# A vision tower's patch embedding: the folded weights by ten matmuls on channel partitions, and x loaded ahead of the large weights

## The chip, the cores and the metric

The kernel runs on the 8 NeuronCores of one Trainium2 chip. Each core computes one of the eight images with the same program; the cores exchange nothing. The time is the device time of the slowest core, in microseconds (us). Engines: PE is TensorE (PEld is its load of stationary weights), DVE is VectorE, ACT is ScalarE, POOL is GpSimd, SP is SyncE, which here only issues DMAs.

## The reference

```python
# tokenizer: patches of 16 steps, stride 8, per vertex; rfft, real and imaginary parts times W
xp = jnp.pad(x, ((0, 0), (0, 0), (0, 8), (0, 0)), mode='edge')          # x (8, 64, 128, 64)
xf = jnp.fft.rfft(patches, axis=-2, norm='ortho')                       # 9 frequencies
x_emb = jnp.concatenate([xf.real..., xf.imag...], -1) @ W.T             # W (64, 2*9*64)
h = concat([cls_tok, x_emb])                                            # 1025 tokens of 64
h = h + retention(layernorm(h))                                         # RoPE, decay mask
h = h + moe(layernorm(h))                                               # 16 experts, top 2
h = h + linear_attention(layernorm(h))
h = h + product_key_memory_attention(layernorm(h))
```

The real Fourier transform is linear, so transform and embedding together are one matrix over (channel, time step in the patch). The kernel computes that matrix (the "folded weights") on the chip from W and a table of cosines and sines, and multiplies x by it.

## The kernel before

All eight cores run `front` (tokenizer, retention, mixture of experts, linear attention), then `memory` and `attention` (the product-key layer). Each engine has its own instruction list, written by hand in a `@block` function, and waits on semaphores; there is no scheduler. Tokens are 9 tiles of 114, in 3 chunks of 342. fp32 matmuls run in two passes, so that 16 matmuls show as 32 operations of PE.

The start of `front` in order:

- SP issues the loads: the table `dft` (18 x 16), the tokenizer's weights `wsp` (18 rows of 16 KB), then three weight matrices to be split into a rounded and a rest part (`to_split`: w1, wqpk, wq, each loaded twice, into partitions 0 to 63 and 64 to 127 of the second half of the tile `kept_sb_table`), then x in four parts `xt[:, r]` of 544 KB, r being the step within half a stride.
- POOL issues the small constants `first_in` (identity, wqk, wv, rope, decay, edge), the class token, then 17 loads named `later` and 7 in `keep["loads"]`.
- PE folds (L305): eight matmuls with 18 rows and 16 columns of stationary data and 512 moving columns each, into partitions 0 to 15. DVE (L585) and ACT (L473) copy the results to `fold`.
- The folded weights stand there with the time step on partitions, while the embedding needs (odd or even step, channel) on partitions. So SP stores `fold` to DRAM (L262), waits for that, and loads it back rearranged as `gw` (L265).
- PE embeds (L314): 16 matmuls, for each half of the 1024 tokens all eight (r, j), accumulated in `psB`. It waits for `s_gw` (the reloaded weights) and for each `s_x[r]`. ACT copies each half to `hT` (L479), PE turns it (L325), DVE copies it to `hin` (L595) and takes the first norm.
- Between its copies of the fold and those of the embedding ACT rounds the three weights (L476) once all six loads are in; DVE subtracts (L593) to get the rests `w1_lo`, `wqpk_lo`, `wq_lo`.
- After the first norm: PE transposes (L340), ACT copies to `xT` (L469), PE computes q and k (L352) and v (L356), DVE rotates (L604 from PSUM, then L609 and L610 from SBUF, L611 scales), ACT copies v (L483), PE transposes q and k (L331).

The mixture of experts (L399, L400, L408) needs the split w1, the q and k of `memory` the other two.

## Time and profile before

| | us |
|---|---|
| median of 3 runs | 1018.74 (1016.97 to 1041.53) |
| the profiled execution | 1008.29 |
| span of its slowest core, core 5 | 1006.3 |
| PE busy in the span | 822.9 (82%) |
| DVE busy | 739.0 (73%) |
| ACT busy | 585.5 (58%) |
| POOL busy | 446.3 (44%) |

The span runs from the first to the last instruction of the core; 2 us lie around it. A share of busy time is a mean over very different stages; for a change in the first 60 us the timeline of that stretch has to be read.

### The profile page before, as it was taken

How to read it: one execution, taken by the hardware profiler on the slowest of the kernel's cores; microseconds unless marked ns; L12 is line 12 of the kernel's file. 1: busy time of each engine (PE TensorE's matmuls, PEld its weight loads, DVE VectorE, ACT ScalarE, POOL GpSimd, SP SyncE). 2: the span in 40 equal slices, each digit the busy share in tenths (PEclk: the TensorE clock that was granted, in tenths of full speed). 3: DMA queues.
4: the chain of work that ended last, by engine and by line, in shares of the span. 5: the costliest groups of instructions: out<-in, count | busy, mean ns of one | idle time of the engine just before them, and what ended most of it. 6: DMA issues, size and time to landing. Idle time of an engine off the chain costs nothing. (4 is left out here: it accounts for less than half of the span.)

```text
span 1006.3 us, 13454 instructions; the slowest of 8 cores (937.5 to 1006.3 us)
## 1 busy us (share of the span) xinstructions
PE 822.9 (82%) x4032; PEld 568.0 (56%) x4032; DVE 739.0 (73%) x2350; ACT 585.5 (58%) x1477; POOL 446.3 (44%) x426
## 2 busy tenths in 40 slices
PE   5477999677788779887877988877987978898896
PEld 0156999355455445444444544544554657777775
DVE  2045325767969978997897899889776757787786
ACT  2021544255547667656666775655766757777775
POOL 6000333100276876776587678758766210211110
PEclk9965566669999989999999999999999989999999
...
GB/s 209 180 1 1 1 2 1 0 1 1 84 40 36 113 38 34 31 114 36 32 29 124 32 31 35 121 29 30 38 35 38 12 1 1 1 1 2 1 2 11
DMA packets 24081, 38.43 MB, mean 38 GB/s; under 512 B 16348, under 2 KB 18176, under 8 KB 23080
## 3 DMA queue, kind: packets, MB, share of 16 engines
...
## 5 line engine op out<-in xcount | busy, mean ns | idle before, releaser
L1096 PE MATMUL memory_psKV<-memory_sb_ww,kept_sb_table 128*128 128x342 f32 x1152 | 394.3, 466 | 8.9 <-ACT memory_sb_kvT L1136 8.4
L985 POOL DMA_INDIRECT memory_sb_fetched<-in_rows_dram,memory_sb_f_index x288 | 335.4, 1165 | 146.8 <-DVE memory_sb_ww L1440 84.4
L1440 DVE SCALAR_TENSOR_TENSOR memory_sb_ww<-memory_psS,memory_sb_ww 128x684 f32<-128x684 f32 x288 | 247.0, 861 | 84.4 <-ACT memory_sb_ww L1207 58.1
L1207 ACT ACTIVATE memory_sb_ww<-memory_psS 128x684 f32<-128x684 f32 x288 | 213.2, 743 | 144.8 <-PE memory_psS L1043 113.7
L1096 PEld LDWEIGHTS memory_psKV<-memory_sb_ww,kept_sb_table 128*128 128x128 f32 x1152 | 213.0, 196 | 88.3 <-ACT memory_sb_kvT L1136 12.9
L1043 PE MATMUL memory_psS<-memory_sb_stack,kept_sb_sel 128*128 128x342 f16 x576 | 135.2, 318 | 75.4 <-DVE memory_sb_ww L1440 71.8
L1043 PEld LDWEIGHTS memory_psS<-memory_sb_stack,kept_sb_sel 128*128 128x128 f16 x576 | 46.5, 99 | 157.3 <-DVE memory_sb_ww L1440 103.1
L1170 ACT ACTIVATE memory_sb_fetched<-memory_sb_fetched,memory_sb_f_weight 114x128 f32<-114x128 f32 x288 | 100.6, 405 | 6.0 <-DMA memory_sb_fetched<-in_rows_dram,memory_sb_f_index 5.9
L1713 ACT CAST attn_sb_ex_hi<-attn_psB 114x342 fp32r<-114x342 f32 x144 | 58.1, 408 | 45.3 <-PE attn_psB L1656 44.0
L289 POOL TENSOR_TENSOR front_sb_hin<-front_sb_hin,kept_sb_table 114x192 f32<-114x192 f32 x40 | 24.4, 610 | 132.8 <-DVE kept_sb_table L705 131.7
L1733 DVE TENSOR_TENSOR attn_sb_ex_lo<-attn_psB,attn_sb_ex_hi 114x342 fp32r<-114x342 f32 x144 | 63.3, 452 | 26.7 <-ACT attn_sb_ex_hi L1713 24.4
L967 POOL TENSOR_TENSOR memory_sb_f_most<-memory_sb_f_wide,memory_sb_f_rows 114x864 f32<-114x864 f16 x18 | 34.9, 1940 | 77.1 <-DVE memory_sb_f_wide L1385 76.4
L1605 POOL TENSOR_TENSOR attn_sb_y<-attn_sb_y,attn_sb_yh 114x192 f32<-114x192 f32 x21 | 12.5, 595 | 121.5 <-DVE attn_sb_yh L1776 121.5
L1692 ACT ACTIVATE attn_sb_pb<-attn_psR,attn_sb_nm 114x456 f32<-114x456 f32 (+3 forms) x120 | 65.0, 556 | 1.2 <-DVE attn_sb_nm L1756 1.1
L1668 PE MATMUL attn_psO<-attn_sb_ex_hi,attn_sb_v 114*128 114x342 f32 x144 | 54.4, 379 | 9.4 <-ACT attn_sb_oT L1719 9.1
L1656 PE MATMUL attn_psB<-kept_sb_ident,attn_sb_pb 114*114 114x114 f32 x360 | 58.8, 261 | 0.6 <-DVE attn_sb_ex_lo L1733 0.6
L408 PEld LDWEIGHTS front_psB<-front_sb_w,front_sb_xt 128*114 128x114 f32 x288 | 57.1, 277 | 0.7 <-issue 0.4
L408 PE MATMUL front_psB<-front_sb_w,front_sb_xt 128*114 128x64 f32 x288 | 53.9, 349 | 0.4 <-DVE kept_sb_table L705 0.3
L1644 PE MATMUL attn_psR<-kept_sb_k2s,attn_sb_q_hi 128*114 128x456 f32 (+3 forms) x120 | 44.8, 377 | 7.1 <-ACT attn_sb_pb L1692 7.1
L1758 DVE TENSOR_REDUCE attn_sb_mx<-attn_psR 114x1 f32<-114x456 f32 (+3 forms) x88 | 44.7, 529 | 2.3 <-PE attn_psR L1647 0.6
L497 ACT ACTIVATE front_sb_xt<-front_psA,front_sb_b 128x342 f32<-128x342 f32 x48 | 26.2, 546 | 31.8 <-PE front_psA L400 31.7
L1656 PEld LDWEIGHTS attn_psB<-kept_sb_ident,attn_sb_pb 114*114 114x114 f32 x360 | 41.3, 136 | 4.3 <-DVE attn_sb_ex_lo L1733 0.8
...
## 6 DMA issues: line engine op xcount, KB each, us to landing
...
front_sb_xt<-in_x_dram SPq DMA_DIRECT2D x4, 544.0 KB, 20.7
...
kept_sb_table<-in_wq_dram SPq DMA_DIRECT2D x2, 256.0 KB, 12.6
front_sb_w<-in_w_dram POOLq DMA_DIRECT2D x1, 512.0 KB, 12.5
...
```

Of the source, the lines that this page charges most:

```text
L408: mm = pe.matmul(psB[0:P, k % NU, ti * D:(ti + 1) * D], hid[:, k % HID, cols_of(ti)], w2[:, k % NE, :], start=True, stop=True)
L985: v.indirect_dma_start(fetched[0:P, n % 2, k, :], None, t["rows"], bass.IndirectOffsetOnAxis(f_index[:, g % 2, ti, k:k + 1], 0)).then_inc( ...
L1043: mm = pe.matmul(psS[:, first_bank(m) + k, 0:C3], sel[:, (kt // 8) % 2, kt % 8, :], stack[:, s % 2, kt // 8, :], start=True, stop=True)
L1096: mm = pe.matmul(psKV[:, 0:C3], tab[:, h % 2, kt, :], ww[:, m % WW, k, :], start=(kt == 0), stop=(kt == KT - 1))
L1170: ins = act.mul(fetched[0:P, n % 2, k, :], fetched[0:P, n % 2, k, :], f_weight[:, g % 2, ti, k:k + 1])
L1207: act.activation(ww[:, m % WW, :, :], bank(m), ACT.Exp).then_inc(s_exp, 1)
L1440: v.scalar_tensor_tensor(ww[:, m % WW, :, :], bank(m), -SHIFT, ww[:, m % WW, :, :], ALU.is_ge, ALU.mult).then_inc(s_weight, 1)
L1656: mm = pe.transpose(psB[0:P, slot[unit] % TURNS, k * P:(k + 1) * P], pb[:, n % 2, k, j * P:(j + 1) * P], ident[0:P, 0:P])
L1668: pe.matmul(psO[:, cols], values, ex_hi[:, at % NEX, cols], start=(j == 0), stop=False)
L1692: act.activation(pb[:, grp[h, g] % 2, i % 3, kc * WIDE * P:kc * WIDE * P + cols], psR[0:P, ring["row", h, i, kc] % RING, 0:cols], ACT.Exp, ...
L1713: act.copy(ex_hi[:, at % NEX, cols], psB[0:P, slot[unit] % TURNS, cols]).then_inc(s_ex_hi, 1)
L1733: v.tensor_tensor(ex_lo[:, at % NEX, cols], psB[0:P, slot[unit] % TURNS, cols], ex_hi[:, at % NEX, cols].bitcast(F32), ALU.subtract).then_ ...
```

## The change

- On the host the tokenizer's weights are laid out as 10 groups of 7 output features: a row is (feature within the group, one of the 18 real and imaginary parts), 126 rows, a column a channel. The table becomes block-diagonal: 7 copies of 18 x 16, 126 x 112.
- SP loads the table (55 KB) and the weights twice, side by side (`wsp[:, n, 0, :]` and `wsp[:, n, 1, :]`, 315 KB each, in pieces of 64 channels or 256 bytes), then the four parts of x, and only then the six loads of the weights to be split, each pair with a semaphore of its own.
- PE folds by ten matmuls: stationary a group's weights (126 rows, 128 columns: the 64 channels twice), moving the table (112 columns). The result has channels on partitions, once for even and once for odd steps. DVE copies the even steps from partitions 0 to 63 straight into `gw`, ACT the odd ones from 64 to 127, in three copies each. The store to DRAM and the two reloads are gone.
- The embedding goes by quarters r: for each part of x both halves of the tokens.
- POOL waits for `s_x[2]` before it issues `later` and `keep["loads"]`, and takes the three subtractions over from DVE. ACT rounds w1 between the copies of the first norm and the copy of v, and the other two behind the copies of q and k.

The loads of SP before and then after, in order (`front_sb_wsp` is the tokenizer's weights, `kept_sb_table<-in_w_dram` w1; `in_wqpk_dram` and `in_wq_dram` the other two to be split):

```order
L252 DMA front_sb_dft<-in_dft_dram 18x16
L253 DMA front_sb_wsp<-in_L_tok_W_dram 18x4096
L256 DMA kept_sb_table<-in_w_dram 64x2048 x2
L256 DMA kept_sb_table<-in_wqpk_dram 64x512 x2
L256 DMA kept_sb_table<-in_wq_dram 64x1024 x2
L258 DMA front_sb_xt<-in_x_dram 128x1088 x4
L262 DMA scratch_folded<-front_sb_fold 16x4096
L265 DMA front_sb_gw<-scratch_folded 64x8x64 x2
L267 DMA kept_sb_table<-in_table_dram 128x4096
```

```order
L261 DMA front_sb_dft<-in_dft_dram 126x112
L263 DMA front_sb_wsp<-in_L_tok_W_dram 126x10x64 x2
L265 DMA front_sb_xt<-in_x_dram 128x1088 x4
L268 DMA kept_sb_table<-in_w_dram 64x2048 x2
L268 DMA kept_sb_table<-in_wqpk_dram 64x512 x2
L268 DMA kept_sb_table<-in_wq_dram 64x1024 x2
L269 DMA kept_sb_table<-in_table_dram 128x4096
```

x has moved ahead of the six loads of weights; store and reload are gone.

ACT from its first copy to that of q and k and a little on, before and then after (`front_sb_w_hi` is the rounded w1, `kept_sb_wqpk_hi` and `kept_sb_wq_hi` the other two; `front_sb_vs` is v):

```order
L473 COPY front_sb_fold<-front_psA 16x512 x4
L476 CAST front_sb_w_hi<-kept_sb_table 128x2048
L476 CAST kept_sb_wqpk_hi<-kept_sb_table 128x512
L476 CAST kept_sb_wq_hi<-kept_sb_table 128x1024
L479 COPY front_sb_qkT<-front_psB 64x512 x2
L464 ACT_TABLE_LOAD
L464 ACTIVATE front_sb_st<-front_sb_st 114x9
L469 COPY front_sb_xT<-front_psA 64x342 x3
L483 COPY front_sb_vs<-front_psA 114x576
L487 COPY front_sb_qkT<-front_psA 64x342 x3
```

```order
L483 COPY front_sb_gw<-front_psA 64x8x28 x2
L483 COPY front_sb_gw<-front_psA 64x8x8
L486 COPY front_sb_qkT<-front_psB 64x512 x2
L470 ACT_TABLE_LOAD
L470 ACTIVATE front_sb_st<-front_sb_st 114x9
L475 COPY front_sb_xT<-front_psA 64x342 x3
L479 CAST front_sb_w_hi<-kept_sb_table 128x2048
L491 COPY front_sb_vs<-front_psA 114x576
L495 COPY front_sb_qkT<-front_psA 64x342 x3
L495 COPY front_sb_qkT<-front_psB 64x342 x3
L479 CAST kept_sb_wqpk_hi<-kept_sb_table 128x512
L479 CAST kept_sb_wq_hi<-kept_sb_table 128x1024
```

The rounding of w1 now stands ahead of the copy of v, the two others behind the copies of q and k.

POOL from its last loads to its first additions, before and then after (`front_sb_w_lo` is the rest of w1):

```order
L279 DMA kept_sb_wo<-in_wo_dram 64x512 x2
L279 DMA kept_sb_causal<-in_causal_dram 114x114
L279 DMA kept_sb_number<-in_number_dram 114x864
L279 DMA kept_sb_zeros<-in_zeros_dram 114x8
L289 ISA
L289 TENSOR_TENSOR front_sb_hin<-front_sb_hin,kept_sb_table 114x192 x40
```

```order
L283 DMA kept_sb_wo<-in_wo_dram 64x512 x2
L283 DMA kept_sb_causal<-in_causal_dram 114x114
L283 DMA kept_sb_number<-in_number_dram 114x864
L283 DMA kept_sb_zeros<-in_zeros_dram 114x8
L286 ISA
L286 TENSOR_TENSOR front_sb_w_lo<-kept_sb_table,front_sb_w_hi 128x2048
L286 TENSOR_TENSOR kept_sb_wqpk_lo<-kept_sb_table,kept_sb_wqpk_hi 128x512
L286 TENSOR_TENSOR kept_sb_wq_lo<-kept_sb_table,kept_sb_wq_hi 128x1024
L296 TENSOR_TENSOR front_sb_hin<-front_sb_hin,kept_sb_table 114x192 x40
```

Three subtractions stand between the loads and the additions of the experts' outputs.

```diff
 C3 = PAD // NU
 EPS = 1e-5
 NE, F = 16, 128
+FOLD, FOLDS = 7, 10
 GAMMA = 0.96875
 LHEADS, HC = 16, 4
 H = 8
...
     c = {}
     c["ident"] = np.eye(128, dtype=np.float32)
     k = np.arange(PATCH)[None, :] * np.arange(PATCH // 2 + 1)[:, None] * (2 * np.pi / PATCH)
-    c["dft"] = (np.concatenate([np.cos(k), -np.sin(k)]) / np.sqrt(PATCH)).astype(np.float32)
+    dft = (np.concatenate([np.cos(k), -np.sin(k)]) / np.sqrt(PATCH)).astype(np.float32)
+    c["dft"] = np.kron(np.eye(FOLD, dtype=np.float32), dft)
     inv = (np.float32(1.0) / np.float32(10000.0) ** (np.arange(0, D, 2, dtype=np.float32) / np.float32(D))).astype(np.float32)
     ang = np.arange(PAD, dtype=np.float32)[:, None] * inv[None, :]
     cs = np.stack([np.cos(ang), np.sin(ang)], 1).astype(np.float32)
...
 
     ident, h2, x4s, tab = keep["ident"], keep["h2"], keep["x4s"], keep["tab"]
     s_tab = keep["s_tab"]
-    folded = nc.dram_tensor("scratch_folded", [PATCH, C_IN * D], F32, kind="Internal").ap()
     with ExitStack() as ctx:
         sb, ps, sem = pool_of(ctx, nc, "front")
-        dft = sb("dft", [18, PATCH])
-        wsp, fold = sb("wsp", [18, C_IN * D]), sb("fold", [PATCH, C_IN * D])
+        dft = sb("dft", [18 * FOLD, PATCH * FOLD])
+        wsp = sb("wsp", [18 * FOLD, FOLDS, 2, C_IN])
         gw = sb("gw", [128, PAIRS, D])
         xt = sb("xt", [128, 4, V_IN, BLOCKS])
         decay, edge = sb("decay", [P, P]), sb("edge", [P, 2])
...
         psA, psB, psC = ps("psA", [128, NU, 512]), ps("psB", [128, NU, 512]), ps("psC", [128, 2, 512])
         tokA, tokB = psA[0:P, :, 0:3 * D], psB[0:P, :, 0:3 * D]
 
-        s_fw, s_gw, s_c1, s_c2 = sem("fold_weights_in"), sem("folded_moved"), sem("consts_in"), sem("later_consts_in")
+        s_fw, s_c1, s_c2 = sem("fold_weights_in"), sem("consts_in"), sem("later_consts_in")
         s_cls = sem("cls_in")
-        s_split_in, s_hi, s_split = sem("weights_to_split_in"), sem("weights_rounded"), sem("weights_split")
+        s_split_in, s_hi, s_split = [sem(f"weights_to_split_in{k}") for k in range(3)], sem("weights_rounded"), sem("weights_split")
         s_x = [sem(f"x_in{r}") for r in range(4)]
-        s_fold, s_fold_v, s_fold_a = sem("fold_ps"), sem("fold_sb_by_vector"), sem("fold_sb_by_scalar")
+        s_fold, s_gw_v, s_gw_a = sem("fold_ps"), sem("folded_by_vector"), sem("folded_by_scalar")
         s_emb, s_hT, s_h0, s_hin = sem("embedded_ps"), sem("embedded_sb"), sem("tokens_ps"), sem("tokens_sb")
         s_dve = sem("dve_chain")
         s_var, s_std = sem("var"), sem("std")
...
             else:
                 eng.wait_ge(s_add_v, added_before(k - EO) - added_before(POOL_ADDS) + 1)
 
+        def folded(k, odd):
+
+            o = 4 * FOLD * k
+            n = min(4 * FOLD, D - o)
+            src = psA[:, k, 0:n * PATCH].rearrange("r (o q two) -> r q o two", q=PAIRS, two=2)
+            rows = slice(64 * odd, 64 * odd + 64)
+            return gw[rows, :, o:o + n], src[rows, :, :, odd]
+
         @block.sync
         def _(sp):
             sp.dma_start(dft[:, :], t["dft"]).then_inc(s_fw, 16)
-            sp.dma_start(wsp[:, :], t["L0_tok_W"]).then_inc(s_fw, 16)
-            for src, raw, _, _ in to_split:
-                for k in range(2):
-                    sp.dma_start(raw[k * D:(k + 1) * D], src).then_inc(s_split_in, 16)
+            for two in range(2):
+                sp.dma_start(wsp[:, :, two, :], t["L0_tok_W"]).then_inc(s_fw, 16)
             for r in range(4):
                 sp.dma_start(xt[:, r, :, :], t["x"][:, r]).then_inc(s_x[r], 16)
-
-            sp.wait_ge(s_fold_v, 4)
-            sp.wait_ge(s_fold_a, 4)
-            sp.dma_start(folded, fold[:, :]).then_inc(s_gw, 16)
-            sp.wait_ge(s_gw, 16)
-            for two in range(2):
-                sp.dma_start(gw[64 * two:64 * two + 64, :, :],
-                             folded.rearrange("(q two) (c o) -> two c q o", two=2, c=C_IN)[two]).then_inc(s_gw, 16)
+            for which_one, (src, raw, _, _) in enumerate(to_split):
+                for k in range(2):
+                    sp.dma_start(raw[k * D:(k + 1) * D], src).then_inc(s_split_in[which_one], 16)
             sp.dma_start(tab[:, 0, :, :], t["table"][:, 0]).then_inc(s_tab[0], 16)
 
         @block.gpsimd
...
 
             for col in (0, SEQ):
                 pool.dma_start(hT[:, col:col + 1], t["cls_tok"]).then_inc(s_cls, 16)
+
+            pool.wait_ge(s_x[2], 16)
             for dst, src in later:
                 pool.dma_start(dst[:], src).then_inc(s_c2, 16)
             for dst, src in keep["loads"]:
                 pool.dma_start(dst[:], src).then_inc(keep["s_loads"], 16)
+            for k, (_, raw, hi, lo) in enumerate(to_split):
+                pool.wait_ge(s_hi, k + 1)
+                nc.gpsimd.tensor_tensor(lo[:, :, :], raw, hi[:, :, :].bitcast(F32), ALU.subtract).then_inc(s_split, 1)
 
             for n in range(POOL_ADDS):
                 u, e = divmod(n, NE)
...
         @block.tensor
         def _(pe):
 
-            pe.wait_ge(s_fw, 32)
-            for n in range(8):
-                if n >= NU:
-                    pe.wait_ge((s_fold_v, s_fold_a)[(n - NU) % 2], (n - NU) // 2 + 1)
-                pe.matmul(psA[0:PATCH, n % NU, :], dft[:, :], wsp[:, n * 512:(n + 1) * 512],
-                          start=True, stop=True).then_inc(s_fold, 1)
-
-
-            pe.wait_ge(s_gw, 48)
-            for half in range(2):
-                for n, (r, j) in enumerate([(r, j) for r in range(4) for j in range(2)]):
-                    if half == 0 and j == 0:
-                        pe.wait_ge(s_x[r], 16)
-                    mm = pe.matmul(psB[0:D, half, :], gw[:, 4 * j + r, :],
-                                   xt[:, r, 32 * half:32 * half + 32, j:j + NPATCH],
-                                   start=(n == 0), stop=(n == PAIRS - 1))
-                mm.then_inc(s_emb, 1)
+            pe.wait_ge(s_fw, 48)
+            for n in range(FOLDS):
+                mm = pe.matmul(psA[:, n // 4, (n % 4) * FOLD * PATCH:(n % 4 + 1) * FOLD * PATCH], wsp[:, n, :, :].rearrange("r w c -> r (w c)"), dft[:, :],
+                               start=True, stop=True)
+                if n in (3, 7, 9):
+                    mm.then_inc(s_fold, 1)
+
+            pe.wait_ge(s_gw_v, 3)
+            pe.wait_ge(s_gw_a, 3)
+            for r in range(4):
+                pe.wait_ge(s_x[r], 16)
+                for half in range(2):
+                    for j in range(2):
+                        mm = pe.matmul(psB[0:D, half, :], gw[:, 4 * j + r, :],
+                                       xt[:, r, 32 * half:32 * half + 32, j:j + NPATCH],
+                                       start=(r == 0 and j == 0), stop=(r == 3 and j == 1))
+                    if r == 3:
+                        mm.then_inc(s_emb, 1)
             pe.wait_ge(s_c1, 16 * len(first_in))
             pe.wait_ge(s_cls, 32)
-            pe.wait_ge(s_fold_v, 4)
-            pe.wait_ge(s_fold_a, 4)
             for i in range(NI):
                 if i in (0, 4):
                     pe.wait_ge(s_hT, 1 + i // 4)
...
                     act.wait_ge(s_xn_ps, NU * which + u + 1)
                     act.copy(dst[:, u, :], src[0:dst.shape[0], u, 0:C3]).then_inc(s_xT, 1)
 
-            for n in range(1, 8, 2):
-                act.wait_ge(s_fold, n + 1)
-                act.copy(fold[:, n * 512:(n + 1) * 512], psA[0:PATCH, n % NU, :]).then_inc(s_fold_a, 1)
-            act.wait_ge(s_split_in, 32 * len(to_split))
-            for _, raw, hi, _ in to_split:
-                act.copy(hi[:, :, :], raw).then_inc(s_hi, 1)
+            def round_weights(k):
+                act.wait_ge(s_split_in[k], 32)
+                act.copy(to_split[k][2][:, :, :], to_split[k][1]).then_inc(s_hi, 1)
+
+            for k in range(3):
+                act.wait_ge(s_fold, k + 1)
+                act.copy(*folded(k, 1)).then_inc(s_gw_a, 1)
             for half in range(2):
                 act.wait_ge(s_emb, half + 1)
                 act.copy(hT[:, 1 + 512 * half:513 + 512 * half], psB[0:D, half, :]).then_inc(s_hT, 1)
             root(1)
             copy_normed(NORM1, xT)
+            round_weights(0)
             act.wait_ge(s_v_ps, 1)
             act.copy(chunked(vs[:, :, :]), tokA).then_inc(s_v, 1)
             for w in range(2):
                 for u in range(NU):
                     act.wait_ge(s_qkT_ps, NU * w + u + 1)
                     act.copy(qkT[:, w, u, :], (psA, psB)[w][0:D, u, 0:C3]).then_inc(s_qkT, 1)
+            round_weights(1)
+            round_weights(2)
             root(2)
             copy_normed(NORM2, x2s)
             roots = 2
...
                         ins.then_inc(done, 1)
                 c.join()
 
-            for n in range(0, 8, 2):
-                dve.wait_ge(s_fold, n + 1)
-                v.tensor_copy(fold[:, n * 512:(n + 1) * 512], psA[0:PATCH, n % NU, :]).then_inc(s_fold_v, 1)
+            for k in range(3):
+                dve.wait_ge(s_fold, k + 1)
+                v.tensor_copy(*folded(k, 0)).then_inc(s_gw_v, 1)
             c.send(v.memset(state[:, 0, :], 0.0))
             c.send(v.memset(mt[:, :, :], 3.0e38))
             c.send(v.memset(xT1[D:D + 1, :, :], 1.0))
             dve.wait_ge(s_c1, 16 * len(first_in))
-
-            for k, (_, raw, hi, lo) in enumerate(to_split):
-                dve.wait_ge(s_hi, k + 1)
-                v.tensor_tensor(lo[:, :, :], raw, hi[:, :, :].bitcast(F32), ALU.subtract).then_inc(s_split, 1)
             dve.wait_ge(s_h0, 1)
             v.tensor_copy(chunked(hin[:, :, :]), tokA).then_inc(s_hin, 1)
             dve.wait_ge(s_hin, 1)
...
 
     o = {}
     o["cls_tok"] = c(a["cls_tok"].reshape(D, 1))
-    o["L0_tok_W"] = c(a["L0_tok_W"].reshape(D, 2, PATCH // 2 + 1, C_IN).transpose(1, 2, 3, 0).reshape(18, C_IN * D))
+    w = np.zeros((FOLD * FOLDS, 18, C_IN), a["L0_tok_W"].dtype)
+    w[:D] = a["L0_tok_W"].reshape(D, 18, C_IN)
+    o["L0_tok_W"] = c(w.reshape(FOLDS, FOLD * 18, C_IN).transpose(1, 0, 2))
     eo = np.concatenate([np.arange(0, D, 2), np.arange(1, D, 2)])
     o["wqk"] = c(np.concatenate([a["L0_attn_W_Q"][:, eo], a["L0_attn_W_K"][:, eo]], 1))
     o["wv"] = c(a["L0_attn_W_V"])
```

## Rows read from the trace of the kernel before

**Rows 1.** Spans of the cores, us, and mean granted TensorE clock (1.0 is 2.4 GHz).
```profile
core 1: 937.5 us, clock 0.947
...
core 5: 1006.3 us, clock 0.906
core 6: 985.7 us, clock 0.910
core 7: 1001.0 us, clock 0.914
```


**Rows 2.** Waits to 90 us, core 5: waiting, awaited: us, times, longest.
```profile
DVE front_sb_hin L595 <- PE front_psA L325: 29.4, 1, 29.4
```


**Rows 3.** Timeline to 56 us, core 5: start, length, engine, line, operation, [idle before].
```profile
6.21 13.83 PE L305 MATMUL front_psA<-front_sb_wsp,front_sb_dft 18*16 18x512 f32 x16 [6.21 <-DMA front_sb_wsp<-in_L_tok_W_dram]
...
20.56 1.89 ACT L476 CAST front_sb_w_hi<-kept_sb_table 128x2048 fp32r<-128x2048 f32 x1
20.74 0.33 SPq L262 DMA_DIRECT2D scratch_folded<-front_sb_fold  x1
...
33.37 1.29 SPq L265 DMA_DIRECT2D front_sb_gw<-scratch_folded  x2
...
39.14 15.61 PE L314 MATMUL front_psB<-front_sb_xt,front_sb_gw 128*64 128x512 f32 x32 [19.10 <-DMA front_sb_gw<-scratch_folded]
...
42.57 0.14 PEld L314 LDWEIGHTS front_psB<-front_sb_xt,front_sb_gw 128*64 128x64 f32 x1 [0.59 <-issue]
43.00 0.14 PEld L314 LDWEIGHTS front_psB<-front_sb_xt,front_sb_gw 128*64 128x64 f32 x1 [0.29 <-issue]
```


**Rows 4.** Issues of DMAs to 40 us: KB each, median us from issue to landing.
```profile
front_sb_xt<-in_x_dram SPq DMA_DIRECT2D x4, 544.0 KB, 20.7
...
scratch_folded<-front_sb_fold SPq DMA_DIRECT2D x1, 256.0 KB, 12.6
front_sb_gw<-scratch_folded SPq DMA_DIRECT2D x2, 128.0 KB, 4.3
```


**Rows 5.** Stretches of core 5: busy us (operations) by engine, clock, DMA share, GB/s.
```profile
6.20:12.00 5.80, 5.79 (x7) 0.97 (x8) 1.14 (x2) 0.57 (x1) 5.80 (x13) 1.00 1.04 210
...
98.00:180.00 82.00, 80.37 (x425) 78.52 (x425) 36.37 (x145) 39.08 (x86) 24.41 (x40) 0.61 0.00 1
```


**Rows 6.** The stretch from 98 us on core 1.
```profile
98.00:180.00 82.00, 69.89 (x492) 61.70 (x492) 55.86 (x211) 45.44 (x101) 28.98 (x44) 0.81 0.00 1
```


**Rows 7.** Timeline 62 to 71 us, core 5.
```profile
62.32 4.18 PE L352 MATMUL front_psB<-front_sb_wqk,front_sb_xT 64*114 64x128 f32 x18
62.42 0.44 ACT L469 COPY front_sb_xT<-front_psA 64x342 f32<-64x342 f32 x1 [0.23 <-PE front_psA L340]
...
67.59 0.76 DVE L609 TENSOR_TENSOR front_sb_qk<-front_sb_ra,front_sb_rb 114x576 f32<-114x576 f32 x1
...
69.05 0.81 DVE L611 TENSOR_SCALAR front_sb_ks<-front_sb_qk,front_sb_edge 114x576 f32<-114x576 f32 x1
69.93 0.64 ACT L483 COPY front_sb_vs<-front_psA 114x576 f32<-114x576 f32 x1 [7.07 <-PE front_psA L356]
70.68 1.51 PEld L331 LDWEIGHTS front_psA<-kept_sb_ident,front_sb_qk 114*64 114x64 f32 x9 [0.98 <-DVE front_sb_ks L611]
```


**Rows 8.** Groups on GpSimd: busy us, mean ns of one, idle before.
```profile
L289 POOL TENSOR_TENSOR front_sb_hin<-front_sb_hin,kept_sb_table 114x192 f32<-114x192 f32 x40 | 24.4, 610 | 132.8 <-DVE kept_sb_table L705 131.7
...
L294 POOL TENSOR_TENSOR front_sb_ra<-front_sb_ra,front_sb_hln_w 114x384 f32<-114x384 f32 x2 | 2.0, 993 | 13.1 <-DVE front_sb_ra L736 13.1
...
L277 POOL DMA_DIRECT2D front_sb_gate_w<-in_gate_w_dram x2 | 1.1, 556 | 0.0
```


**Rows 9.** Timeline 155 to 157 us: GpSimd beside VectorE.
```profile
155.61 0.35 DVE L681 TENSOR_TENSOR front_sb_hin<-front_sb_hin,front_sb_ln_g 114x192 f32<-114x192 f32 x1
...
155.77 0.64 POOL L289 TENSOR_TENSOR front_sb_hin<-front_sb_hin,kept_sb_table 114x192 f32<-114x192 f32 x1 [1.22 <-DVE kept_sb_table L705]
...
155.99 0.63 DVE L681 TENSOR_TENSOR front_sb_hin<-front_sb_hin,front_sb_ln_b 114x192 f32<-114x192 f32 x1
```


## The prediction

> **What bounds the kernel now.** I read the cores first. Core 5 sets the time with 1006.3 us, core 7 is next with 1001.0 [rows 1]. All run one dependent chain from front to back, so what shortens the chain near its start shortens the span, unless a later wait takes it up.
>
> Then the waits to 90 us. The longest is that of the copy of the tokens (L595) for the tokenizer, 29.4 us [rows 2]. The timeline says what fills that time: PE folds from 6.21 us for 13.83 us, SP issues the store of the folded weights at 20.74, can issue the reload only at 33.37, and PE embeds from 39.14 to 54.75 after an idle wait of 19.10 us [rows 3]. The store of 256 KB took 12.6 us to land, for it stands in SP's queue behind x, whose parts took 20.7 us; a reload took 4.3 us [rows 4]. While this goes on the transfers are the limit: the DMA engines' share is 1.04 at 210 GB/s [rows 5]. So three things stand in a row: a slow fold, a round trip behind 4 MB of other loads, and the embedding.
>
> The pace tells the clock here. A pass of 512 columns took 13.83/16 = 0.86 us in the fold; in the embedding, passes after 42.57 us follow each other every 0.43 us (43.00 less 42.57) [rows 3]. That is 1.2 GHz and 2.4 GHz. (The share 1.00 of the 6.20 row [rows 5] only says that no change was recorded yet.)
>
> **The change part by part**, on core 5.
>
> *Start of the fold.* Before, PE started at 6.21 when 18 x 4096 and 18 x 16 numbers (296 kB) were in. After, it waits for 126 x 112 and twice 126 x 640 numbers, 56 + 645 = 701 kB, 405 kB more. POOL's first three constants (identity, wqk, wv, 115 kB) are issued as early and come in between; rope, the big one, is issued later and I leave it out. (405 + 115)/210 = 2.5 us, so the fold starts at 6.2 + 2.5 = 8.7. (In other words 4.8 us of issue, start and landing, 6.2 less 296/210 = 1.4, and then the bytes at 210 GB/s; I use this below.) Bounds: 405 kB alone gives 8.1, and 6.2 would be no loss at all, if the wider load ran that much faster. The new load comes in pieces of 256 bytes, like the reload: that pair, 262 kB, took 39.14 - 33.37 = 5.8 us with its latency [rows 3], 45 GB/s; 645 kB at that pace from 1.2 us on gives 15.5. The reload was two small transfers, mostly latency, beside other loads, so I stay near the low end.
>
> Here a page speaks against the change. The Trainium skill ("DMA: Bandwidth & Descriptors", Specifications and Why small descriptors are slow) says that pieces under 512 bytes miss the line rate, a piece of 256 bytes costing 11 cycles instead of 8. By that the 645 kB would cost some 3/8 more of their 3.1 us, an estimate of 1.1 us; the trace of before cannot show it apart from the reload's latency.
>
> *The fold.* Ten matmuls, 20 passes of 112 columns with 128 columns of weights to load. The nearest are the 18 passes of L352, 128 columns moving and 114 loaded, 4.18 us at the low clock, 0.232 each [rows 7]. With a slightly longer load I take 0.24: 20 x 0.24 = 4.8 us, against 13.8. Bounds: half of it, 2.4, at the high clock; 9.0 if loads and passes didn't overlap. It ends at 13.5. The last copy of 64 values per partition is put at 0.3 with its semaphores (ACT's copy of 342 takes 0.44 [rows 7]); `gw` is ready at 13.8. Store, reload and their waits, 39.14 - 20.04 = 19.1 us, are gone.
>
> *x.* It could be the next to be late. Ahead of part 0 come 701 kB and POOL's 430 kB, then 557 kB each. By the same reckoning part 0 is in at 4.8 + 1.69/0.21 = 12.9, part 3 at 4.8 + 3.36/0.21 = 20.8. PE asks for them at 13.8, 17.5, 21.2 and 24.9. All are in, with 0.9 us to spare at the first and 4.1 at the last.
>
> *The embedding.* Same 32 passes. Before, 15.6 us with the first 3.4 us at the low clock (39.14 to 42.57). All at 0.43 would be 13.7. The full-width fold now runs until just before and may raise the clock earlier, where the old one, 18 rows by 16 columns, never did in 13.8 us; I take the middle, 14.7. It ends at 28.5 instead of 54.75: **26.2 us earlier**. The order by quarters finishes both halves together; the last copy starts right behind PE as before, and the first half's has the last four passes, 1.7 us, to hide in. Nothing lost.
>
> *Rounding on ACT.* The cast of w1 takes 1.89 us [rows 3]. ACT is free from 62.86 and idle 7.07 us before the copy of v at 69.93 [rows 7]; it is hidden. Queued behind it are that copy and with it PE's transposes: they are late only if w1 lands over 5.1 us after ACT asks, at 62.86 - 26.2 = 36.7. w1 (1.05 MB) follows x (in at 20.8) and shares with POOL's loads: at half of 210 GB/s 10 us, so 30.8. Margin 6 us, 11 with ACT's idle time. The other two casts lie in ACT's idle time behind the copies of q and k. POOL's later loads start when part 2 is in, at 4.8 + 2.80/0.21 = 18.1; 24 of them at 0.556 us [rows 8] put the last issue at 31.4, and with the slowest landing above, 20.7, they are in by 52, ahead of the second norm's matmuls at about 91 - 25 = 66.
>
> *The subtractions on POOL.* Before, DVE did them while it waited; nothing is won there. On POOL 192 values per partition cost 0.610 and 384 cost 0.993 us [rows 8], 2.0 ns each, so 2048 cost 0.99 + 1664 x 0.0020 = 4.3 us. In the old time frame it runs from 62.86 + 1.89 = 64.8 to 69.2 with its start. DVE's rotation from two SBUF tiles (L609) stands at 67.59 [rows 7], in the middle of it. What that means is in the trace: L681 takes 0.35 us alone, and 0.63 when it begins at 155.99 beside a POOL addition that ends at 156.41 [rows 9], which is 0.42 late less what it overlapped. So L609 runs from about 69.2, 1.6 us late, and DVE ends at 71.5 instead of 69.86. PE's transposes wait for that and for the copy of v, ready at 70.57; they start some 0.9 to 1.0 us late. **Loss 1.0 us**, between 0 (no blocking) and 1.9. The Trainium skill ("SBUF — State Buffer", the rules on the shared port pair) says that a VectorE instruction with two SBUF inputs waits for the whole of a GpSimd one that reads SBUF, and that the second to issue loses; by it the loss is the 1.0, by plain sharing of the port it would be about half. The trace agrees with the rule.
>
> **Sum.** 26.2 - 1.0 = 25.2 us. The profiled execution took 1008.3, of which 1006.3 is the span: 983.1 for it. The median of the runs is 1018.7, 10.4 higher than the profiled one, and I take the gain off that: **993.5**.
>
> **Rivals.**
> 1. *The small pieces cost what the reload's did.* The fold starts at 13 to 15.5, the gain falls by 4.5 to 7: 20 us, 998.5. For it: the reload's 45 GB/s [rows 3]. Against: two transfers of 128 KB are mostly latency.
> 2. *The stage of the experts changes its clock.* Core 1 ran it at a mean clock of 0.81, core 5 at 0.61 [rows 5, 6]; core 1 is 69 us shorter in all [rows 1], some 27 of them by its full-clock stretch in this stage (my reading of the share: 0.20 of 82 us at up to double pace, with what follows). The same program can so go either way on a core. If the slowest two, 1006.3 and 1001.0, both turned, core 6 with 985.7 less 25 would set the time, 20 us more: 973.5. If only core 5 did, 5 more. Core 5 can hardly lose, its stage being at the low clock already.
> 3. *The clock stays low through the embedding.* 32 x 0.86 = 27.4 instead of 14.7: gain 12.5, 1006. Against: it rose within 3.4 us before.
> 4. *The other side: the 126-row load does not spread over the DMA engines.* The early flow of 210 GB/s is 13 GB/s for each of 16. On one engine 701 kB take 54 us, the fold starts at about 57 instead of 8.7 and x, queued behind, is late with it; 48 lost against 25 won: 1018.7 + 23 = 1042. It decides from a fold start at 33.9 on, that is below 701/(33.9 - 4.8) = 24 GB/s. Against: the 114-row constants and the 18-row load of before had no such trouble. The Trainium skill ("DMA: Bandwidth & Descriptors", Why a DMA increments its semaphore by 16 and not by 1) has the number of engines as the largest divisor up to 16 of the row count: 14 for 126, but 1 for 127. By it this rival falls; no row here shows a count.
> 5. *The change does not do what it says:* the chain is held elsewhere and a later wait eats it (w1 or the later constants late). For w1 it needs 5.46 MB (x, w1 and as much of POOL's) to be later than 36.7 + 5.1 = 41.8, a flow below 5.46/(41.8 - 4.8) = 148 GB/s where 210 is seen. Gain 15, 1004.
>
> **How the numbers follow.** Likeliest case 0.66, 993.5, its own range 988 to 999. Rival 1 0.15, rival 2 0.06, rival 3 0.05, rival 4 0.02, rival 5 0.06. The range of 980 to 1003 leaves out rivals 3 and 4, most of 5 and half of 2 and what scatter of the later stages adds (the median and the profiled run differ by 10). Faster by over 2% needs a gain of 20.4 us, about what a measurement here can tell from no change: the likeliest case nearly whole, a third of rival 1, rival 2: 0.77. Within 2%: 0.21. Slower: rival 4, 0.02.
>
> **What would show it.** Fold start at 8.7 (6.2 to 11), 20 passes in 4.8 us, embedding from 13.8 to 28.5 with no wait for x; PE's wait for `gw` no longer on a DMA. POOL's first subtraction about 4.3 us and L609's counterpart late and back to back with its end. From 28.5 on every stage about 25 us earlier, the stage of the experts as long as before on core 5. Wrong would be: PE's wait for the tokenizer's weights past 13 us, a wait on x, on w1 in ACT, or on the later constants, or a stage after 60 us that is longer than before.

## The result and the profile after

| us | before | after |
|---|---|---|
| median of 5 runs each | 1018.74 (1006.62 to 1041.53) | 977.74 (959.49 to 992.18) |
| the profiled execution | 1008.29 | 966.25 |
| span of its slowest core | 1006.3 (core 5) | 964.4 (core 7) |
| span of core 5 | 1006.3 | 955.0 |

The ratio is 0.9483, with a 95% interval of 0.9354 to 0.9611. It leaves out executions in which the cores of one die were disturbed; all medians here are over all executions.

The spans and clocks of the cores after:

```profile
core 0: 941.5 us, clock 0.914
core 1: 936.9 us, clock 0.918
...
core 5: 955.0 us, clock 0.936
core 6: 958.7 us, clock 0.907
core 7: 964.4 us, clock 0.923
```

Against [rows 1], core 5 is 51.3 us shorter and its mean clock went from 0.906 to 0.936; core 1 is 0.6 us shorter and its clock went down, from 0.947 to 0.918. A front that is some 25 us shorter on every core does neither. The timeline of the front on core 7 (start, length, engine, line, operation, idle before):

```profile
1.24 1.83 SPq L263 DMA_DIRECT2D front_sb_wsp<-in_L_tok_W_dram  x2
...
3.10 6.24 SPq L265 DMA_DIRECT2D front_sb_xt<-in_x_dram  x4
...
10.24 4.55 PE L310 MATMUL front_psA<-front_sb_dft,front_sb_wsp 126*128 126x112 f32 x20 [10.24 <-DMA front_sb_wsp<-in_L_tok_W_dram]
...
14.82 0.22 DVE L595 COPY front_sb_gw<-front_psA 64x64 f32<-64x64 f32 x1 [0.41 <-PE front_psA L310]
...
15.13 13.92 PE L321 MATMUL front_psB<-front_sb_xt,front_sb_gw 128*64 128x512 f32 x32 [0.34 <-DVE front_sb_gw L595]
...
20.56 1.03 POOL L281 DMA_DIRECT2D front_sb_gate_w<-in_gate_w_dram  x2 [14.79 <-DMA front_sb_xt<-in_x_dram]
```

Against [rows 3]: the fold takes 4.55 us for 13.83, the embedding follows it at once and waits 0.34 us for a copy instead of 19.10 for a reload; it never waits for x on this core. It ends at 29.05. Over the eight cores it ends between 27.5 and 30.4 (mean 28.6), where it ended between 50.8 and 55.8 (mean 53.6): 24.9 us earlier.

A little later, on the same core:

```profile
37.14 1.90 ACT L479 CAST front_sb_w_hi<-kept_sb_table 128x2048 fp32r<-128x2048 f32 x1
...
39.12 4.50 POOL L286 TENSOR_TENSOR front_sb_w_lo<-kept_sb_table,front_sb_w_hi 128x2048 fp32r<-128x2048 f32 x1 [5.99 <-ACT front_sb_w_hi L479]
...
41.97 2.28 DVE L615 TENSOR_TENSOR front_sb_qk<-front_sb_ra,front_sb_rb 114x576 f32<-114x576 f32 x1
44.17 0.75 DVE L616 TENSOR_TENSOR front_sb_qk<-front_sb_ra,front_sb_rb 114x576 f32<-114x576 f32 x1
```

The rounding does not wait for w1. DVE's first rotation, between two tiles of SBUF, stands beside POOL's subtraction and shows 2.28 us where its equal behind it takes 0.75. It ends at 44.25, 0.63 us behind the end of POOL's (43.62), so nearly all of its own work stands behind POOL's end.

The rest of the gain lies in the stage of the experts (PE's L405, L406 and L414). The same stretches in windows: length, PE busy (operations), granted clock, DMA share, GB/s. First the whole stage of core 5 in the kernel before, to set beside [rows 5]:

```profile
97.80:174.30 76.50, 75.67 (x394) 0.58 0.00 1
```

Then after: core 7 in two parts, core 6 in three, core 0 whole.

```profile
74.80:79.50 4.70, 4.70 (x21) 0.51 0.00 0
79.50:123.80 44.30, 43.22 (x374) 1.00 0.01 2
```
```profile
70.60:73.50 2.90, 2.90 (x12) 0.51 0.00 0
73.50:93.90 20.40, 19.57 (x173) 1.00 0.01 2
93.90:139.60 45.70, 45.70 (x213) 0.50 0.00 1
```
```profile
70.70:147.20 76.50, 75.67 (x393) 0.58 0.00 1
```

The same operations, some 395, take 49, 69 or 76.5 us. On core 7 the clock goes from 1.2 to 2.4 GHz 4.7 us behind the start and stays; on core 6 it goes up after 2.9 us and falls back 20.4 us later; on core 0 it is low for most of the stage. Call these the short, the middle and the long form. Before, core 1 alone was short, core 7 middle and six were long; after, 3, 4, 5 and 7 are short, 2 (65 us) and 6 (69 us) middle, 0 and 1 long. Core 5's span adds up so: its tokens' transposes (L331 before, L337 after) start at 44.2 instead of 70.7 (26.5 us); from there to the experts it takes 29.0 instead of 27.1 (1.9 lost, the clock being low there); the experts' stage takes 48.9 instead of 76.5 (27.6 won). Together 52.2, of 51.3 measured; behind the stage 0.9 is lost.

So half of this core's gain is the forecast one, and the other half is a stage that the change does not touch. Over all eight cores of the two profiled executions the mean span goes from 974.8 to 941.1, 33.7 us: 24.1 up to the tokens' transposes, 11.7 in the experts' stage, and 0.6 and 1.5 lost between the two and behind the stage. No other stretch has a share in the gain. The experiments ask, first, whether the steps of the front are what I said, and, second, what sets the form of the experts' stage.

To compare more than the slowest core I use two measures of all executions of a kernel, profiled or not: the mean span over all cores, and the share of core executions with a mean clock of 0.93 or more, which for these kernels is nearly the share in the short form. In 112 profiled core executions of these kernels 49 were short; 45 had such a clock, all of them short ones. Before has 976.1 us and 0.16 (17 executions of 8 cores, on the chip of the first experiments), after 942.9 and 0.475 (the 5 executions above). The difference of 33.2 us is near the sum of 24.9 of front less 0.8 for the blocked rotation, and an estimated 0.31 x 27 = 8.5 us of experts' stage.

### The profile page after: what moved, and what is told of

It reads as the page before. It is cut to its first block and busy times, and to the rows that moved or that the text cites. A ratio compares the mean times of both kernels' runs of the same rounds, so it can differ in the third digit from the quotient of the medians.

```text
span 964.4 us, 13456 instructions; the slowest of 8 cores (914.0 to 964.4 us)
## 1 busy us (share of the span) xinstructions
PE 792.3 (82%) x4036; PEld 547.2 (57%) x4036; DVE 735.1 (76%) x2346; ACT 582.1 (60%) x1476; POOL 455.8 (47%) x429
## 5 line engine op out<-in xcount | busy, mean ns | idle before, releaser
L1739 DVE TENSOR_TENSOR attn_sb_ex_lo<-attn_psB,attn_sb_ex_hi 114x342 fp32r<-114x342 f32 x144 | 63.4, 452 | 26.7 <-ACT attn_sb_ex_hi L1719 24.4
L1675 PE MATMUL attn_psO<-attn_sb_ex_lo,attn_sb_v 114*128 114x342 f32 x144 | 43.7, 305 | 0.0
L1651 PE MATMUL attn_psR<-kept_sb_k2s,attn_sb_q_lo 128*114 128x456 f32 (+3 forms) x120 | 39.4, 336 | 0.0
L414 PEld LDWEIGHTS front_psB<-front_sb_w,front_sb_xt 128*114 128x114 f32 x288 | 35.9, 183 | 1.1 <-ACT front_sb_xt L507 0.6
## 6 DMA issues: line engine op xcount, KB each, us to landing
front_sb_xt<-in_x_dram SPq DMA_DIRECT2D x4, 544.0 KB, 13.8
```

The lines of the kernel that those rows point to most:

```text
L1739: v.tensor_tensor(ex_lo[:, at % NEX, cols], psB[0:P, slot[unit] % TURNS, cols], ex_hi[:, at % NEX, cols].bitcast(F32), ALU.subtract).then_ ...
```

## Experiments on the front

Each kernel is compared with the kernel before on the same chip; chips differ by some us and in which cores are the slowest.

**The changed kernel once more** (nothing edited).

> The changed kernel once more, untouched, for the spread of its executions and the share of cores that have the short experts' stage. Theory A (the 33 us by which the mean core is faster are about 25 us of front and about 8 us of the experts' stage, in which more cores reach the high clock): mean core span 938 to 945 us, share of core executions at a mean clock of 0.93 or more 0.35 to 0.55, median of the slowest core 970 to 985. Theory B (the front alone; the first five executions were lucky): share near the kernel before's 0.2, mean core span 948 to 952, median 985 to 995.

Measured: median 984.8 (962.6 to 1014.0, 8 runs) against 1010.5; mean core span 944.2, share 0.56. Theory A holds for the mean, with the share just above its range. The median of the slowest core is 7 us above that of the first measurement; in seven of the eight executions the slowest core had a mean clock below 0.93, as a core without the short form has, but what part of the 7 us is chance or the chip is not known.

**x behind the weights to be split**, all else as changed.

```diff
+            for which_one, (src, raw, _, _) in enumerate(to_split):
+                ...
             for r in range(4):
                 sp.dma_start(xt[:, r, :, :], t["x"][:, r]).then_inc(s_x[r], 16)
-            for which_one, (src, raw, _, _) in enumerate(to_split):
-                ...
```

> One change: the six transfers of the weights to split (1.5 MB) are issued ahead of x again, everything else as in the changed kernel. My step says that x ahead of them is worth most of the wait: with 210 GB/s the weights take about 7 us of the DMA ahead of x, so x's four parts land at 20 to 28 us instead of 13 to 21, the embedding (13.9 us when nothing is late) starts at about 19 to 20 and ends at 33 to 37 us, 5 to 8 us later than the 28 to 30 us of the changed kernel. Rival: the order of loads is nearly free (as the loads of the kernel before in the new order alone showed, about 1 us), and the embedding ends within 2 us of where it did, since the fold's end at about 15 us is what it waits for.

Core 7 of this kernel:

```profile
9.72 4.61 PE L310 MATMUL front_psA<-front_sb_dft,front_sb_wsp 126*128 126x112 f32 x20 [9.72 <-DMA front_sb_wsp<-in_L_tok_W_dram]
10.05 2.05 SPq L268 DMA_DIRECT2D front_sb_xt<-in_x_dram  x4
...
20.11 16.86 PE L321 MATMUL front_psB<-front_sb_xt,front_sb_gw 128*64 128x512 f32 x32 [5.78 <-DMA front_sb_xt<-in_x_dram]
```

The embedding now waits 5.78 us for x and takes 16.86 us instead of 13.92, the clock here rising only at 26.0, 5.9 us behind its start. It ends at 36.6 to 37.6 on the cores (mean 37.0), 8.4 us later than with x first, a little more than I expected. The order of loads is worth 8 of the 25 us, once the fold is short. The mean core span shows it too, 953.0 against 944.2 for the changed kernel; the median of the slowest core does not, 984.4 (972.2 to 1032.3, 4 runs) against 984.8.

**Only the order of loads, on the kernel before** (x ahead of the weights to be split, POOL's later loads behind x's third part, rounding and subtraction later).

> The kernel before with the order of loads alone: x, then the store and reload of the folded weights, then the weights to be split and rounded later; GpSimd's later loads behind part 2 of x. The fold stays as it is. Expected: the fold ends at 20 as before, the store lands some 3 to 5 us after its issue at 20.7 instead of 12.6 us, the embedding starts at 27 to 30 instead of 39, and ends 10 to 12 us earlier than before, 14 to 16 later than in the changed kernel. If the store still lands at 33, the transfers' total and not their order was the bound.

```profile
21.47 0.33 SPq L259 DMA_DIRECT2D scratch_folded<-front_sb_fold  x1
25.46 2.02 SPq L262 DMA_DIRECT2D front_sb_gw<-scratch_folded  x2
...
37.77 16.40 PE L315 MATMUL front_psB<-front_sb_xt,front_sb_gw 128*64 128x512 f32 x32 [17.00 <-DMA front_sb_gw<-scratch_folded]
```

The store lands in 4.0 us where it took 12.6, but the reload, which shares the queues with the loads set free behind x, takes 10.0 us to land where it took 4.3 [rows 4]. PE starts the embedding at 37.7 in the mean over the cores, where it started at 37.6, and ends it at 53.9 for 53.6. My expectation of 10 to 12 us missed: the order alone gives nothing, for the round trip only moves its wait. (The "about 1 us" in the expectation before this one was taken from single cores.) So the order pays only when the round trip is gone, and the fold without the round trip pays 16.5 us even with x last (53.6 less 37.0, the kernel above). Its single execution took 994.5 against 1007.7, which is not the front's doing: all eight cores had the short form (48.7 to 49.1 us).

**The tokenizer's weights loaded once.** Whole rows of 2,560 bytes, and twenty matmuls of 64 columns to the two halves of the partitions.

```diff
-            for two in range(2):
-                sp.dma_start(wsp[:, :, two, :], t["L0_tok_W"]).then_inc(s_fw, 16)
+            sp.dma_start(wsp[:, :, :], t["L0_tok_W"]).then_inc(s_fw, 16)
...
             for n in range(FOLDS):
-                mm = pe.matmul(psA[:, n // 4, ...], wsp[:, n, :, :].rearrange("r w c -> r (w c)"), dft[:, :],
-                               start=True, stop=True)
+                for two in range(2):
+                    mm = pe.matmul(psA[64 * two:64 * two + 64, n // 4, ...], wsp[:, n, :], dft[:, :],
+                                   start=True, stop=True)
```

> One change: the tokenizer weights are loaded once, in whole rows of 2,560 bytes, and turned by twenty matmuls of 64 columns instead of ten of 128, so that SP issues one transfer of 10 KB a row where it issued two in 256-byte pieces (1.83 us for the pair, with x's four issues right behind at 6.24 us). If small pieces hold back the fold and x (my first rival), the fold starts about 1.5 to 2 us earlier (at 7 to 8 us) and x lands earlier by as much; the fold itself then costs 20 weight loads of the same kind, about the same 4.5 us or up to 1.5 us more. Embedding ends 0.5 to 2 us earlier. If they don't, the fold starts where it did and ends no earlier. In the slowest core's time the difference is below what it shows; the start of the fold and the end of the embedding on each core decide.

```profile
5.20 4.00 PE L310 MATMUL front_psA<-front_sb_dft,front_sb_wsp 126*64 126x112 f32 x40 [5.20 <-DMA front_sb_wsp<-in_L_tok_W_dram]
...
9.55 1.74 PE L321 MATMUL front_psB<-front_sb_xt,front_sb_gw 128*64 128x512 f32 x2 [0.35 <-DVE front_sb_gw L595]
```

The fold starts at 5.0 to 5.9 us instead of 8.8 to 10.2, and 40 passes with 64 columns to load take 4.00 us, not more than 20 with 128. The embedding ends at 24.0 in the mean, 4.6 us earlier, where I expected 0.5 to 2. So the doubled load in pieces had a real price in the shipped form, some 4 us, twice what I now expected. The 315 KB saved would take 1.5 us at the 210 GB/s of [rows 5], an estimate; the rest must then lie in the short pieces and their issue (1.83 us for the pair, 0.37 for the one). The Trainium skill ("DMA: Bandwidth & Descriptors", Why small descriptors are slow) puts a 256-byte piece at 11 cycles instead of 8, an estimate of 1.1 us here; direction and order of size agree. A version with the same bytes in whole rows, the two copies one behind the other, was meant to part the doubling from the pieces; it gave no result, so the two stay unparted.

And yet the time did not fall: median 982.4 (5 runs) against 984.8 for the changed kernel, mean core span 945.5 against 944.2, for the share is 0.275 against 0.56. The fall of the share is worth 0.285 x 27 = 7.7 us of experts' stage, an estimate, and so more than takes up the 4.6 us won in the front.

**The subtractions on VectorE again** (one behind the scaled keys, two behind the addition to the tokens).

> The changed kernel with the three subtractions back on DVE, behind the scaled keys and behind the addition of the retention, where DVE waits anyway. If the subtraction on GpSimd holds DVE's rotation back (2.28 us for 0.76), PE's transposes of q and k start 0.9 to 1.1 us earlier after the end of the embedding, 15.9 us behind it instead of 16.8. If it does not, 16.8 stays. What the shift does to the experts' clock is open; share between 0.2 and 0.6.

```profile
42.20 0.76 DVE L612 TENSOR_TENSOR front_sb_qk<-front_sb_ra,front_sb_rb 114x576 f32<-114x576 f32 x1
42.87 0.75 DVE L613 TENSOR_TENSOR front_sb_qk<-front_sb_ra,front_sb_rb 114x576 f32<-114x576 f32 x1
43.66 0.81 DVE L614 TENSOR_SCALAR front_sb_ks<-front_sb_qk,front_sb_edge 114x576 f32<-114x576 f32 x1
44.39 2.28 DVE L619 TENSOR_TENSOR front_sb_w_lo<-kept_sb_table,front_sb_w_hi 128x2048 fp32r<-128x2048 f32 x1
45.32 1.89 PE L334 MATMUL front_psA<-kept_sb_ident,front_sb_qk 114*64 114x114 f32 x9 [0.82 <-ACT front_sb_vs L488]
```

The rotation (L612) takes 0.76 us again, and the transposes start 16.0 us behind the embedding's end (core 4) as before the change, 16.8 after it. The block cost 0.8 us; the 1.0 was right within its bounds. On VectorE the subtraction takes 2.28 us, behind the scaled keys, where PE's transposes do not wait for it. Median 976.3 (7 runs) against 1007.7, mean core span 939.7, share 0.41. This agrees with the rule of the Trainium skill ("SBUF — State Buffer", Who interferes with whom) that of a VectorE instruction with two SBUF inputs and a GpSimd one that reads SBUF the second to issue waits for the whole of the first.

**Both together** (loaded once, subtractions on VectorE).

> Two changes together: the subtractions of the split weights are on VectorE again (two of them behind the token copy) and the tokenizer weights come once in whole rows. If both gains add, the first PE transposes behind the embedding start 16.0 us after its end (16.8 in the changed kernel) and the embedding ends 0.5 to 2 us earlier: 1.3 to 2.8 us off every core. Mean core span 936 to 941 us against 938 to 945 for the changed kernel. If the experts' stage varies as before, the slowest core's time does not tell it apart from the changed kernel, within 1%.

Measured: median 969.4 (952.6 to 981.0, 6 runs) against 1010.5, ratio 0.9442 (0.9354 to 0.9529); embedding ends at 22.8 to 24.9, transposes start 16.0 later; mean core span 933.0, share 0.46. The gains add: in the profiled executions the transposes start 5.4 us earlier in the mean than in the changed kernel. Its median beats the changed kernel's 984.8 on the same chip, though the ranges overlap, and its mean core is 11 us shorter, where I expected 936 to 941. 5.4 of that is the front. In the profiled executions another 2.5 us lie between the transposes and the experts' stage, a stretch that takes 24.4 to 29.0 us on different cores of these two kernels; the rest stays open, and it is not the experts' stage, whose short form was rarer here. No version was clearly better than this one.

## Experiments on the form of the experts' stage

**Warming.** Ten matmuls of 128 x 512, whose result is thrown away, ahead of the stage, in the kernel before and in the changed one.

```diff
             pe.wait_ge(s_split, 1)
+            for _ in range(10):
+                pe.matmul(psA[:, 0, :], w1_hi[:, 0, :], w1_hi[:, 0:4, :].rearrange("p e f -> p (e f)"), start=True, stop=True)
```

> The kernel before, with 10 extra matmuls of 128 x 128 x 512 on PE directly ahead of the experts' stage, their result thrown away. Theory A (the part of the gain that was not forecast is the clock of the experts' stage: cores that enter it with dense work behind them run it in some 49 us instead of 76): PE's pass through the stage (first L405-like matmul to last) is 48 to 52 us on all 8 cores, the extra matmuls cost 3 to 4.3 us, every core of the kind that was cold ends some 22 to 24 us earlier, the slowest core at 980 to 986. Rival B (the stage's length does not hang on what PE did just before; the execution after was lucky or the clock is set by the load of the die): stage still 76 us on most cores, time 3 to 4 us longer than before.

> The changed kernel with the same 10 extra matmuls. Theory A: all 8 cores in the short form of the experts' stage; cores that were long gain 23, cores that were short lose 4; slowest core 955 to 965, little scatter between runs, while the changed kernel without them scatters from 959 to 992. Then before_warm less after_warm is the change's gain at equal clock: 24 to 27 us. Rival B: 3 to 4 us slower than the changed kernel, same scatter.

Core 1 of the first, its experts' stage in three parts:

```profile
102.30:103.70 1.40, 1.40 (x4) 0.50 0.00 0
103.70:124.90 21.20, 20.37 (x171) 0.96 0.01 2
124.90:172.40 47.50, 47.50 (x222) 0.51 0.00 1
```

The clock was high on all eight cores from at most 1.7 us behind the stage's start, but on six of them (as here) fell again some 20 us on, while the small matmuls of the gates and biases stand between those of the experts. Median 1008.8 (12 runs) against 1014.2, share 0.42; in the changed kernel 989.6 against 1014.2, share 0.15. The expectation that all cores would be short missed: a high clock at the start does not last by itself.

**Denser work there.** Warmed, with the first matmul of units 13 to 22 issued three times (two results thrown away) and the biases spread over three units, in the changed kernel.

> The changed kernel with 10 thrown-away matmuls ahead of the experts' stage as in e2, and dense work kept up through the stretch where e1 and e2 lost the clock again (units 13 to 22): each of these units repeats its first matmul twice more, and the 9 small matmuls of the expert biases are spread over three units. Theory A: all 8 cores pass the stage at the high clock, from 76 or 69 us to 50 to 52; every core ends within 5 us of the short form it has in the changed kernel; slowest core 960 to 968 and little scatter, beside 959 to 992 for the changed kernel. Rival B (another cause takes the clock away): 69 or 76 us on some cores still, slowest core 985 or more.

Stage 51 to 54 us on six cores, 69 and 73 on the others; median 982.2 (8 runs) against 1007.7, mean core span 945.5. More cores keep the clock, not all as expected, and the time is no better than the changed kernel's elsewhere: the short form with the added work takes 51 us for 49, besides the ten matmuls ahead of it.

**A delay.** Two memsets on VectorE (0.54 us each, with their waits 1.5 us) ahead of the copy of the tokens, in the kernel before and in the changed one.

> The kernel before with two extra memsets of 576 values in DVE's chain ahead of the copy of the tokens, some 1 to 1.5 us of pure delay. Theory A in its stronger form (the share of cores with the short experts' stage depends on when the stages fall after the embedding, which is tied to the moment the clock rose in it): the share of cores with a short stage changes from 1 in 8 to half or more, and the time falls by 10 to 25 us although work was added. Weaker form (pure chance of each execution): the share stays near 1 in 8 and the time is 1 to 1.5 us longer.

> The changed kernel with the same pure delay on DVE as e3 (two memsets, 1 to 1.5 us) ahead of the copy of the tokens. Strong form of theory A: the share of executions of a core with a mean clock of 0.93 or more, 19 of 40 in the changed kernel, moves clearly (e3 moved it from 0.16 to 0.54 on the kernel before); direction not forecast, I expect down to 0.2 to 0.35, and the time up by 8 to 20 us. If the front end's length alone counted, the time would be 1 to 1.5 us longer at an unchanged share.

A delay in the chain made the kernel before faster: 1000.5 (6 runs) against 1014.2, mean core span 969.8 against 976.1, share 0.54 against 0.16. In the changed kernel it did nothing clear: 974.6 (6 runs) against 1007.7, share 0.56, where I had expected it to drop; the changed kernel itself was not run on that chip. So it is neither a pause as such nor work as such. With the kernels above, 80 core executions without added matmuls were profiled, and they sorted themselves. The form goes with where the stage's start falls between the moments at which that core's clock can be seen to switch. Going through these places the long form is followed by a longer one (81 to 86 us), that by the short, then the middle (69, at its end 65), then the long again. In the short form the clock rises 3.7 to 5.0 us behind the stage's start and stays high to its end; in the middle form after 2.8 to 3.6 us, for 20.5 us; in the long one only after 26.3 to 26.6 us; in the 81 us after 25.6 to 26.3, and in the 86 us not at all. Six cores of the kernel before start their stage within 0.3 us of one place, that of the long form. This asks for a test with the same delay in three sizes.

**One, two and four memsets directly ahead of the second norm**, some 12 us before the stage, in the kernel before.

```diff
+            for _ in range(1):      # 2, 4
+                c(v.memset(ks[:, :, :], 0.0))
             norm(h2[:, :, :], xn[:, :, :], 2, s_xn, x2)
```

> The kernel before, with one memset on VectorE (0.74 us with its wait) ahead of the second normalization, about 11 us ahead of the experts' stage; nothing else moves. Theory P (place): the form of the experts' stage (49, 65 to 69, 76 or 81 to 86 us) is set by where its start falls against the moments at which this core's clock can switch; six of the eight cores of the profile before start it at nearly the same place (form 76), and 0.74 us later is the place of the form 81 to 86. So most cores take 81 to 86 us, the share of core executions at a mean clock of 0.93 or more stays below 0.2, and the median is 5 to 12 us above before's. Rival L (luck, or any delay helps by giving the engine a pause): the share rises as with the delay of 1.5 us ahead of the attention (0.54), or stays as before, and the time is not above before's.

> The same with two memsets (1.5 us). Theory P: 1.5 us later is the place of the short form, so five or more of the eight cores take 49 us, the share rises to 0.6 or more, and the median is 985 to 1000, 12 to 25 us below before's, for a delay added to the chain. Rival L: the same as with one memset, within the scatter.

> The same with four memsets (3.0 us). Theory P: the places come round again, and 3.0 us later lies near the place of the forms 65 to 69 and 76: few cores take 49 us, share below 0.3, median within 8 us of before's. Rival L: if a delay helps as such, a longer one helps at least as much as 1.5 us.

| delay | median | before | share | mean core | stage by core, us |
|---|---|---|---|---|---|
| 0.74 us | 1022.1 (4 runs) | 1010.4 | 0.13 | 984.1 | 86, 49, 86, 86, 86, 76, 76, 81 |
| 1.5 us | 992.3 (4 runs) | 1010.4 | 0.66 | 962.8 | 49, 49, 69, 69, 81, 49, 81, 49 |
| 3.0 us | 1009.9 (10 runs) | 1010.4 | 0.20 | 974.4 | 69, 69, 69, 49, 76, 69, 69, 69 |
| none | 1010.4 (13 runs) | | 0.14 | 973.6 | |

The stage of core 0 in these three, in order:

```profile
92.30:178.60 86.30, 85.48 (x392) 0.50 0.00 1
```
```profile
93.20:142.20 49.00, 47.90 (x393) 0.95 0.00 2
```
```profile
96.90:165.90 69.00, 68.18 (x393) 0.65 0.00 1
```

0.74 us of delay cost 12 us (all four runs, 1020.9 to 1037.8, lie above all thirteen of the kernel before, 999.5 to 1017.9), 1.5 us won 18 (ratio 0.9758, 0.9707 to 0.9809), 3.0 us changed nothing (0.999, 0.9925 to 1.0055). A reading by luck or by a pause does not give three such results, forecast one by one; the place does. With these and the next kernel 112 core executions are profiled, and sorted by place their forms follow each other without one overlap: 21 long, 19 of 81 to 86 us, 49 short, 20 of 69 and 3 of 65. One number of the expectations missed: with 1.5 us four cores were short, not five or more.

**The best version with 2.2 us of delay** at the same point.

> The changed kernel with the weights loaded once, the subtractions on VectorE and three memsets (2.2 us) ahead of the second normalization. In the profile without the memsets (969.4 median, mean core span 933.0, share 0.46) five of eight cores take 69 us with the clock high for 20.5 us only. Theory P: 2.2 us later these five fall on the short form (49 us), and the two short ones on another form; share 0.55 to 0.75, mean core span 928 to 934, median 950 to 966. Rival L: share about 0.46 and the time 2 us above that of the kernel without memsets.

Measured: median 968.4 (4 runs) against 1010.4, mean core span 938.3, share 0.53; five cores short, two at 81, one at 76. Without the delay it was 969.4, 933.0 and 0.46 on another chip, so nothing was won. In the profile without it five cores take 69 us and three 49 (not two, as the expectation says); with it three of those five are short, and of the three short ones one went to 81. The cores of this kernel start their stage at several places, and what a fixed delay brings to one it takes from another. The numbers expected missed by a few us, and the share by 0.02. A fixed delay is a test here, not a remedy.

## Why the prediction was wrong

993.5 was forecast, 980 to 1003; measured 977.7, below the range. Faster by over 2% was right, and the steps of the front came out near their terms.

- *Start of the fold* 8.7: measured 8.8 to 10.2. Right in size for the shipped form, by luck in part. The sum charged the bytes alone. By it the weights once in whole rows (379 kB with the table) would start the fold at 4.8 + (379 + 115)/210 = 7.2, and the second copy would cost 1.5 us; measured were 5.0 to 5.9, and 4 us for the doubled, short pieces. Rival 1 put the pieces' cost too high (13 to 15.5).
- *The fold* 4.8: 4.55 on core 7. *gw ready* 13.8: 13.5 to 15.1. *x* in time at every quarter: on seven cores; on core 6 its first part came last, 0.1 us behind `gw`, so the margin of 0.9 us was too wide. With x late the wait was 5.78 us. *Embedding* 14.7, ending at 28.5: 13.9 to 15.7, ending at 27.5 to 30.4. The clock rose within 1.6 us of the embedding's start on seven cores, 3.6 us behind it on core 3; I had taken the middle of 3.4 us and nothing.
- *26.2 us earlier*: 27.3 on core 5, 24.9 in the mean.
- *Rounding* and *later loads* hidden: yes. *POOL's block* 1.0: 4.50 us for the operation (4.3 forecast), 0.8 lost. The row it was read from [rows 9] shows 0.28 us more (0.63 for 0.35) for 0.42 us of overlap, not 0.42; the profile after, with the end 0.63 us behind POOL's, shows the wait better.
- **The step that failed** is in the sum and in rival 2: 25.2 us was taken off with the experts' stage as long as before, and "the stage of the experts changes its clock" got 0.06, as something that "can go either way on a core". The rows were there ([rows 5, 6]: 0.61 beside 0.81), and the 27 us put on core 1's advantage came out (27.6 between the forms), though its working from the shares was loose. That a core in the long form "can hardly lose" was wrong: with 0.74 us of delay four cores took 86 us, 10 more. What I missed is that the draw is not fair and not fixed. The form follows from when the stage starts, to a fraction of a microsecond, and six cores of the kernel before stood at one bad place. Any edit ahead of that stage moves them, so keeping the old form on core 5 was itself an unlikely case: 0.16 of short forms became 0.475 to 0.56. In the profiled executions both of the slowest cores, 5 and 7, were short after (core 7 from the middle form, core 5 from the long one): what rival 2 had priced at 973.5, near the 977.7 measured.
- The size of the miss depends on the draw too: the second measurement, 984.8 against 1010.5 on its chip, shows a gain of 25.7 us, and 29.4 by its mean core (944.2 against 973.6); the first showed 41.0, and 33.2 by the mean core against the 17 executions of another chip. That 25.7 is close to the forecast 25.2 is luck: the share of short forms rose there too, from 0.16 to 0.56.

What stays open: why the clock falls back or stays, given the place. In each of the 52 core executions without added matmuls in which the clock fell inside the stage, it fell between 0.2 us before and 1.8 us behind the end of the biases' 18 small operations; in the 49 short ones it stayed high past them. So the fall goes with these and depends on when they come; the rule itself was not found, nor why the kernel before gathers at one place.
